# Second expert layer in four quarters of the array: three bursts of four 64x64 products

## Chip, cores and metric

The kernel runs on one core of a Trainium2 chip. The metric is device time in microseconds (us). The core has five engines that run their own instruction streams and meet at semaphores: TensorE (PE, with its weight loads as PEld), VectorE (DVE), ScalarE (ACT), GpSimd (POOL) and SyncE (SP), which starts transfers.

## What is computed

An audio tower over `x` of 32 x 750 x 64: a depthwise convolution with batch normalisation and PReLU, one block of a linear attention, and a mixture of six experts with two chosen per token. The change touches the middle of the experts:

```python
expert_logits = jax.nn.softmax(rh @ router_w2 + router_b2, axis=-1)
top_w, top_i = jax.lax.top_k(expert_logits, TOP_K)
routing_weights = jax.nn.softmax(top_w, axis=-1)
h1 = jax.nn.relu(jnp.einsum('bsd,edh->bseh', features, expert_w1) + expert_b1)
h2 = jax.nn.relu(jnp.einsum('bseh,ehf->bsef', h1, expert_w2) + expert_b2)
expert_out = jnp.einsum('bsef,efo->bseo', h2, expert_w3) + expert_b3
sel = jnp.take_along_axis(expert_out, top_i[:, :, :, None], axis=2)
combined = jnp.sum(sel * routing_weights[..., None], axis=2)
```

All six experts are computed for all tokens; the gates are zero for those not chosen. D, H and the width of an expert are 64.

## The kernel before

The 32 batches go through in 16 pairs, each with 2 x 375 tokens. A pair takes five stages, and the program is a software pipeline: step `s` runs stage F (front, pair s), A (keys, values, queries, pair s-1), B_ (attention, pair s-2), M (router and first expert layer, pair s-3) and N (second and third expert layer, pair s-4) together, each engine in an order written out by hand in its `step` function. Steps 0 to 5 are peeled, steps 6 to 15 are a loop of two steps, and steps 16 to 19 are peeled again. Stage N runs in steps 4 to 19, once for each of the 16 pairs.

The experts stand in pairs `j` (J = 3): the two experts of a pair lie on partitions 0 to 63 and 64 to 127 of `e1`, `e2` and `e2g`. `w2[:, j, :]` is a 128x128 weight with one expert's 64x64 block in the upper left, the other's in the lower right, and zeros in the other two quarters. `expert2(n, i)` (L394) is one product of fp32 for `j = i // 2` and batch `b = i % 2`, 375 columns, into PSUM bank `bh[i % 2]`; ScalarE's `relu2(n, i)` (L696, the ACTIVATE at L685) empties that bank into `e2`. So the two banks alternate: product `i` waits for relu `i - 2`. The six products of a step stand at four places of the PE order: 0 and 1 at the start, 2 between the two groups of transposes at L371, 3 behind the router's first layer (`router_hidden`), 4 between `spread` 1 and the averaging product L592, and 5 behind `spread` 2. Both groups of transposes at L371 write the bank `bl`: first pair m's (`hl2`), emptied by DVE at L1056 into `l2`, then pair a's (`hl1`), emptied by ACT at L783 into `l1`. L592 writes the bank `bs`, out of which DVE reads the logits at L927 and L931.

`spread` (L404) copies the gates to 64 partitions each with the 0/1 weights `pick`; `gated` (L909, DVE) multiplies `e2` by them into `e2g`; `third_layers` (L472) applies `w3`. The first expert layer (`expert1`, L382) uses the same two banks `bh`; its first product of a step, in bank 0, waits for `relu2(n, 4)`.

Each fp32 product shows in the trace as two weight loads and two MATMULs, one pair after the other, so the 96 products of the second layer are 192 MATMULs of L401.

Of the kernel before, what the change touches and what calls it, by code (L numbers as in the profile page):

```python
# [6 lines left out]
F16 = mybir.dt.float16  # L7
ALU = mybir.AluOpType
ACT = mybir.ActivationFunctionType
# [35 lines left out]
def audio_tower(nc, x, w, const, out, E, H, RH, TAPS):  # L45
# [15 lines left out]
    NT = 3  # L61
# [13 lines left out]
    with ExitStack() as ctx:  # L75
# [6 lines left out]
        def sem(name):  # L82
# [7 lines left out]
        pick_in = sb("pick_in", [4 * E, J, 128])  # L90
        pick = sb("pick", [128, J, 128], F16)
        rank_in = sb("rank_in", [128, E + 2])
# [13 lines left out]
        w2 = sb("w2", [128, J, 128])  # L106
        w3 = sb("w3", [128, J, C])
        b3 = sb("b3", [4 * E, C])
# [8 lines left out]
        b1 = cols[:, TAPS + 6:TAPS + 6 + J]  # L117
        b2 = cols[:, TAPS + 6 + J:TAPS + 6 + 2 * J]
        br1 = cols[0:RH, TAPS + 6 + 2 * J:]
# [88 lines left out]
        E1P, E1A = Count(sem("expert1_product"), 2 * J), Count(sem("expert1_relu"), 2 * J)  # L208
        E2P, E2A = Count(sem("expert2_product"), 2 * J), Count(sem("expert2_relu"), 2 * J)
        GP, GA = Count(sem("gates_spread"), 2 * J), Count(sem("gated"), 2 * J)  # L210
# [6 lines left out]
            (pick_in[:, :, :], const["pick"]), (b3[:, :], w["b3"]), (rank_in[:, :], const["rank"]),  # L217
            (wr2_in[:, :], w["wr2"]), (w2[:, :, :], w["w2"]), (w3[:, :, :], w["w3"]),
        ]
# [145 lines left out]
        def _(pe):  # L365
# [27 lines left out]

            def expert2(n, i):  # L394
                j, b = i // 2, i % 2

                if i < 2:
                    pe.wait_ge(E1A.sem, E1A.at(2 * J - 1 + i, n))
                else:
                    pe.wait_ge(E2A.sem, E2A.at(i - 1, n))  # L400
                nc.tensor.matmul(bh[i % 2][:, 0:T], w2[:, j, :], e1[:, j, b * NT:(b + 1) * NT, :],  # L401
                                 start=True, stop=True).then_inc(E2P.sem, 1)

            def spread(n, slot, A, M, i):  # L404
                j, b = i // 2, i % 2
                if i >= 2:
                    pe.wait_ge(GA.sem, GA.at(i - 1, n))
                elif A:

                    pe.wait_ge(KE.sem, KE.at(2 * i + 2, n + 3))  # L410
                elif M:
                    pe.wait_ge(RA.sem, RA.at(i + 1, n + 1))
                elif worked(n - 1):
                    pe.wait_ge(GA.sem, GA.at(2 * J - 1 + i, n - 1))
                if i == 0:
                    pe.wait_ge(RT.sem, RT.at("copy", n))
                nc.tensor.matmul(bk[i % 2][:, 0:T], pick[:, j, :],  # L417
                                 gateT[:, slot, b * NT:(b + 1) * NT, :],
                                 start=True, stop=True).then_inc(GP.sem, 1)
# [52 lines left out]
            def third_layers(n, slot, B_, half):  # L472

                pe.wait_ge(GA.sem, GA.at(2 * J - 1 + half, n))
                if half == 0:

                    if B_:
                        pe.wait_ge(AT.sem, AT.at("scaled", n + 2))
                    elif worked(n - 1):
                        pe.wait_ge(EO.sem, EO.at("copy", n - 1))  # L480
                for g in range(half * NT, (half + 1) * NT):
                    dst = bt[0:TP, g * C:(g + 1) * C]
                    nc.tensor.matmul(dst, gateT[:, slot, g, :], b3_parts[:, :],
                                     start=True, stop=False)
                    for j in range(J):
                        i = nc.tensor.matmul(dst, e2g[:, j, g, :], w3[:, j, :],  # L486
                                             start=False, stop=j == J - 1)
                i.then_inc(EO.sem, 1)

            def step(s, slot, at_work):  # L490
# [8 lines left out]
                if N:  # L499
                    expert2(n, 0)  # L500
                    expert2(n, 1)

                    pe.wait_ge(RT.sem, RT.at("low", n))

                    if worked(b):
                        pe.wait_ge(L1.sem, L1.at("copy", b))
                    else:
                        pe.wait_ge(L2.sem, L2.at("copy", n))
                    for g in range(G):
                        i = nc.tensor.transpose(bl[:, g * TE:g * TE + TP],  # L510
                                                gate_wide[:, g * GATES:g * GATES + 128],
                                                ident16[0:TP, 0:TP])
                    i.then_inc(RT.sem, 1)
# [26 lines left out]
                if M:  # L540
# [6 lines left out]
                    turn_split(bl, hl2, L2)  # L547
                if N:
                    expert2(n, 2)
                if A:  # L550
# [9 lines left out]
                if N:  # L560
                    expert2(n, 3)
                if A:
# [18 lines left out]
                if N:  # L581
                    spread(n, slot, A, M, 1)
                    expert2(n, 4)
                if F:
# [9 lines left out]
                if N:  # L594
                    spread(n, slot, A, M, 2)
                    expert2(n, 5)
                if B_:
# [73 lines left out]
        def _(act):  # L671
# [9 lines left out]

            def expert_relu(P_, A_, dst, bias, pair, i):
                j, b = i // 2, i % 2
                act.wait_ge(P_.sem, P_.at(i + 1, pair))
                nc.scalar.activation(dst[:, j, b * NT:(b + 1) * NT, :],  # L685
                                     bh[i % 2][:, 0:T].rearrange("p (j t) -> p j t", j=NT),
                                     ACT.Relu, bias=bias[:, j:j + 1]).then_inc(A_.sem, 1)

            def relu1(m, i):
                if i == 0:  # L690

                    if worked(m - 1):
                        act.wait_ge(E2P.sem, E2P.at(2 * J, m - 1))
                expert_relu(E1P, E1A, e1, b1, m, i)

            def relu2(n, i):  # L696
                if i == 0:

                    if worked(n - 1):
                        act.wait_ge(GA.sem, GA.at(2 * J, n - 1))  # L700
                expert_relu(E2P, E2A, e2, b2, n, i)

# [46 lines left out]
            def step(s, slot, at_work):  # L749
# [57 lines left out]
                if S:  # L807
                    act.wait_ge(s_w, 16 * len(weight_loads))
                    nc.scalar.activation(ident16[:, :], ident, ACT.Copy)
                    nc.scalar.activation(pick[0:GATES, :, :], pick_in[:, :, :], ACT.Copy)  # L810
                    nc.scalar.activation(wr2[0:RH + 1, :], wr2_in[:, :], ACT.Copy)
                    act.wait_ge(HALF.sem, HALF.at("kept", 0))
                    nc.scalar.activation(b3_hi[:, :], b3[:, :], ACT.Copy).then_inc(HALF.sem, 1)
# [57 lines left out]
        def _(dve):  # L871
# [8 lines left out]
            V.memset(kv_bias[:, :, :], 0.0).then_inc(s_fill, 1)  # L880
            V.memset(pick[:, :, :], 0.0).then_inc(s_fill, 1)
            V.memset(b3_parts[:, :], 0.0).then_inc(s_fill, 1)
# [472 lines left out]
```

## Time and profile before

| | us |
|---|---|
| median of 3 runs | 407.31 (407.22 to 407.48) |
| the profiled execution | 407.97 |
| its span, first to last instruction | 406.1 |
| PE busy in it | 355.6 (88%) |
| DVE busy | 296.2 (73%) |
| ACT busy | 279.5 (69%) |
| POOL busy | 160.4 (39%) |

The span lies 1.9 us under the profiled execution's own time. A PE row's start is when the MATMUL began; its end is modelled and overlaps the start of the next, so the distance between starts is what one costs in a row of them. In the timeline several equal instructions in a row stand as one row (x4).

### The profile page before, as it was taken

Reading aid. Unit: us, or ns where it says so; the run is one execution under the profiler, and the core shown is the slowest. Engines: PE = TensorE matmul, PEld = TensorE weight load, DVE = VectorE, ACT = ScalarE, POOL = GpSimd, SP = SyncE. Lnnn points to the kernel's source line nnn. Section 1 sums busy time; section 2 is a strip of 40 time slices with the busy share of each in tenths; the row PEclk is TensorE's granted clock in tenths of the full one; section 3 lists DMA queues with packets and bytes.
Section 4 is the critical chain, followed back from the end, with each engine's and each line's share of the span. In section 5 each row is a group of like instructions: output and inputs, shape, how many; then the busy total and the mean of one; then the engine's idle time right before and its main releaser. Section 6 shows DMA issues by size and latency. Waiting matters only on the chain.

```text
span 406.1 us, 9479 instructions
## 1 busy us (share of the span) xinstructions
PE 355.6 (88%) x2678; PEld 285.0 (70%) x2678; DVE 296.2 (73%) x1158; ACT 279.5 (69%) x583; POOL 160.4 (39%) x165
## 2 busy tenths in 40 slices
PE   0436787999999999999999999999999999999994
PEld 0324575767878787868687878787877787777564
DVE  5445466678787888889797978887888886757540
ACT  1355446597787878787878787879696967646540
POOL 0040425161717172635354453536271718062100
PEclk9999555699999999999999999999999999999998
DMA  5112101000110102020202020202020000000000
GB/s 124 45 34 43 24 16 38 2 1 2 30 30 24 36 19 42 6 51 2 54 0 57 0 57 0 57 0 57 0 52 5 19 0 21 2 19 2 19 21 21
DMA packets 29437, 10.44 MB, mean 26 GB/s; under 512 B 24814, under 2 KB 29286, under 8 KB 29414
## 3 DMA queue, kind: packets, MB, share of 16 engines
q1 hardware_dynamic: 28866, 9.86, 10.4%
q10 hardware_dynamic: 548, 0.30, 0.3%
q8 instruction: 11, 0.18, 0.2%
q14 instruction: 12, 0.10, 0.1%
HBM read 7.09 MB, written 3.07 MB: 25 GB/s over the span
## 4 chain that ended last, share of the span: by engine, by line
PE 77%; DVE 7%; ACT 6%; issue 4%; DMA 2%; POOL 1%; SPq 0%; POOLq 0%; ACTq 0%; DVEq 0%
PE bt L486 16%; PE bh L401 11%; PE bt L537 6%; PE bs L578 5%; PE bs L632 5%; PE bh L379 4%; PE bh L380 4%; PE bx L653 4%; PE bl L371 4%; PE bx L424 3%; PE bk L417 3%; ACT e L685 2%; DVE kk L1105 2%; DMA x_in<-x_dram 2%; PE bk L455 2%
## 5 line engine op out<-in xcount | busy, mean ns | idle before, releaser
L685 ACT ACTIVATE e<-bh,cols 128x375 f32<-128x375 f32 x192 | 101.0, 571 | 5.3 <-PE bh L380 2.2
L401 PE MATMUL bh<-e,w 128*128 128x375 f32 x192 | 74.7, 485 | 0.1
L486 PE MATMUL bt<-w,e2g 128*125 128x64 f32 x576 | 72.6, 277 | 0.0
L486 PEld LDWEIGHTS bt<-w,e2g 128*125 128x125 f32 x576 | 69.1, 189 | 0.6
L917 DVE TENSOR_TENSOR e2g<-e,bk 128x375 f32<-128x375 f32 x96 | 51.8, 542 | 6.6 <-PE bk L417 4.7
L326 POOL TENSOR_TENSOR bn<-bn,minus_half 128x1 f32<-128x1 f32 x16 | 8.9, 558 | 85.7 <-DVE bn L1126 85.7
L905 DVE SCALAR_TENSOR_TENSOR y<-xT,cols,y 128x375 f32<-128x375 f32 x64 | 38.9, 607 | 4.6 <-ACT y L774 2.9
L379 PE MATMUL bh<-l,stack_hi 128*128 128x375 f16 x96 | 31.7, 331 | 8.7 <-ACT e L685 8.6
L336 POOL TENSOR_TENSOR kn<-kn,minus_half 64x2 f32<-64x2 f32 x16 | 11.1, 697 | 69.2 <-DVE kn L1228 69.2
L401 PEld LDWEIGHTS bh<-e,w 128*128 128x128 f32 x192 | 32.5, 190 | 6.3 <-issue 0.7
L424 PE MATMUL bx<-const_in,x_in 125*128 125x125 f32 x96 | 18.8, 312 | 17.9 <-DMA x_in<-x_dram 10.4
L711 ACT ACTIVATE xT<-bx 128x375 f32<-128x375 f32 x32 | 26.9, 840 | 9.2 <-PE bx L424 9.0
L380 PE MATMUL bh<-l,stack_lo 128*128 128x375 f16 x96 | 31.6, 330 | 0.0
L343 POOL TENSOR_TENSOR ln<-ln,minus_half 125x6 f32<-125x6 f32 x16 | 26.6, 1660 | 12.8 <-DVE ln L1250 12.7
L417 PE MATMUL bk<-gateT,pick 128*128 128x375 f16 x96 | 30.7, 323 | 0.8 <-DVE e2g L917 0.8
L312 POOL TENSOR_TENSOR att_v<-att,v 125x384 f32<-125x384 f32 x16 | 14.9, 930 | 32.8 <-DVE att L1066 32.8
L632 PEld LDWEIGHTS bs<-v,kk 125*128 125x128 f32 x192 | 26.1, 211 | 2.0 <-issue 1.1
L632 PE MATMUL bs<-v,kk 125*128 125x65 f32 x192 | 26.2, 291 | 0.7 <-DVE bn L1126 0.7
L424 PEld LDWEIGHTS bx<-const_in,x_in 125*128 125x128 f32 x96 | 12.0, 164 | 20.8 <-issue 13.5
L359 POOL TENSOR_TENSOR y_out<-y_out,e_out 125x384 f32<-125x384 f32 x16 | 17.0, 1061 | 23.8 <-ACT e_out L865 23.8
L537 PE MATMUL bt<-kvn,q 128*125 128x65 f32 x192 | 25.3, 286 | 0.0
L537 PEld LDWEIGHTS bt<-kvn,q 128*125 128x125 f32 x192 | 24.7, 207 | 0.0
(159 smaller groups left out, 886.2 us busy)
## 6 DMA issues: line engine op xcount, KB each, us to landing
x_in<-x_dram SPq DMA_DIRECT2D x32, 187.5 KB
out_dram<-y_out SPq DMA_DIRECT2D x32, 93.8 KB
stack<-stack_dram SPq DMA_DIRECT2D x1, 336.0 KB
const_in<-squares_const SPq DMA_DIRECT2D x1, 192.0 KB, 2.4
w<-w_dram ACTq DMA_DIRECT2D x1, 192.0 KB
w<-w_dram SPq DMA_DIRECT2D x1, 96.0 KB
head<-head_dram ACTq DMA_DIRECT2D x1, 48.2 KB
pick_in<-pick_const ACTq DMA_DIRECT2D x1, 36.0 KB
```

Of the source, the lines that this page charges most:

```text
L379: nc.tensor.matmul(dst, stack_hi[:, col:col + n], rhs, start=True, stop=False)
L380: return nc.tensor.matmul(dst, stack_lo[:, col:col + n], rhs, start=False, stop=True)
L401: nc.tensor.matmul(bh[i % 2][:, 0:T], w2[:, j, :], e1[:, j, b * NT:(b + 1) * NT, :], start=True, stop=True).then_inc(E2P.sem, 1)
L417: nc.tensor.matmul(bk[i % 2][:, 0:T], pick[:, j, :], gateT[:, slot, b * NT:(b + 1) * NT, :], start=True, stop=True).then_inc(GP.sem, 1)
L424: i = nc.tensor.transpose(bx[:, j * TP:(j + 1) * TP], x_in[:, slot, half * NX // 2 + j, :, :].rearrange("p b c -> p (b c)"), ident[0:TP, 0 ...
L486: i = nc.tensor.matmul(dst, e2g[:, j, g, :], w3[:, j, :], start=False, stop=j == J - 1)
L537: i = nc.tensor.matmul(bt[0:TP, g * (C + 1):(g + 1) * (C + 1)], q2[:, g, :], kvn[:, g // NT, :], start=True, stop=True)
L632: i = nc.tensor.matmul(bs[:, h_ * (C + 1):(h_ + 1) * (C + 1)], kk[:, g, :, :], v1[:, 1 - slot, g, :], start=j == 0, stop=j == NT - 1)
L685: nc.scalar.activation(dst[:, j, b * NT:(b + 1) * NT, :], bh[i % 2][:, 0:T].rearrange("p (j t) -> p j t", j=NT), ACT.Relu, bias=bias[:, j: ...
L711: nc.scalar.activation(dst[:, half * NX // 2:(half + 1) * NX // 2, :], bx[:, 0:T].rearrange("p (j t) -> p j t", j=NX // 2), ACT.Copy).then ...
L905: V.scalar_tensor_tensor(out=y[:, :], in0=xT[:, k:k + 2 * T:2], scalar=conv_w[:, k:k + 1], in1=y[:, :], op0=ALU.mult, op1=ALU.add).then_in ...
L917: V.tensor_tensor(e2g[:, j, b * NT:(b + 1) * NT, :], e2[:, j, b * NT:(b + 1) * NT, :], bk[i % 2][:, 0:T].rearrange("p (j t) -> p j t", j=N ...
```

## The change

`expert2` is now called three times a step, once for each pair of experts `j`. A call is four products of 64 rows by 64 columns, each in a quarter of the array: for batch 0, the two experts in the upper left and lower right quarter into bank 0; for batch 1, in the lower left and upper right quarter into bank 1, so that there the two experts come out on exchanged partitions. The relus, the gates' weights and the third layer's weights for batch 1 use a second copy with the halves exchanged (`b2`, `pick`, `w3` get a second index). The burst waits until both banks are free, and its last product alone signals; both relus of a pair wait for that signal.

```diff
-            def expert2(n, i):
-                j, b = i // 2, i % 2
-
-                if i < 2:
-                    pe.wait_ge(E1A.sem, E1A.at(2 * J - 1 + i, n))
+            def expert2(n, j):
+
+                if j == 0:
+                    pe.wait_ge(E1A.sem, E1A.at(2 * J, n))
                 else:
-                    pe.wait_ge(E2A.sem, E2A.at(i - 1, n))
-                nc.tensor.matmul(bh[i % 2][:, 0:T], w2[:, j, :], e1[:, j, b * NT:(b + 1) * NT, :],
-                                 start=True, stop=True).then_inc(E2P.sem, 1)
+                    pe.wait_ge(E2A.sem, E2A.at(2 * j, n))
+                pe.sem_inc(carrier)
+                for b, low in ((0, 0), (0, 1), (1, 1), (1, 0)):
+                    rows, cols_ = (bass.ds(C * low, C), bass.ds(C * (low ^ b), C))
+                    i = nc.tensor.matmul(bh[b][cols_, 0:T], w2[rows, j, C * low:C * (low + 1)],
+                                         e1[rows, j, b * NT:(b + 1) * NT, :],
+                                         start=True, stop=True)
+                i.then_inc(E2P.sem, 1)
...
-                nc.tensor.matmul(bk[i % 2][:, 0:T], pick[:, j, :],
+                nc.tensor.matmul(bk[i % 2][:, 0:T], pick[:, b, j, :],
...
-                        i = nc.tensor.matmul(dst, e2g[:, j, g, :], w3[:, j, :],
+                        i = nc.tensor.matmul(dst, e2g[:, j, g, :], w3[:, half, j, :],
...
-                act.wait_ge(P_.sem, P_.at(i + 1, pair))
+                act.wait_ge(P_.sem, P_.at(count, pair))
...
-                expert_relu(E2P, E2A, e2, b2, n, i)
+                expert_relu(E2P, i // 2 + 1, E2A, e2, b2[:, i % 2, i // 2:i // 2 + 1], n, i)
...
-            (wr2_in[:, :], w["wr2"]), (w2[:, :, :], w["w2"]), (w3[:, :, :], w["w3"]),
+            (wr2_in[:, :], w["wr2"]), (w2[:, :, :], w["w2"]), (w3[:, 0, :, :], w["w3"]),
+            (w3[0:C, 1, :, :], w["w3"][C:2 * C]), (w3[C:2 * C, 1, :, :], w["w3"][0:C]),
+            (b2[:, 0, :], w["cols"][:, B2:B2 + J]),
+            (b2[0:C, 1, :], w["cols"][C:2 * C, B2:B2 + J]),
+            (b2[C:2 * C, 1, :], w["cols"][0:C, B2:B2 + J]),
...
-                    nc.scalar.activation(pick[0:GATES, :, :], pick_in[:, :, :], ACT.Copy)
+                    nc.scalar.activation(pick[0:GATES, 0, :, :], pick_in[:, :, :], ACT.Copy)
+                    nc.scalar.activation(pick[0:GATES, 1, :, 0:C], pick_in[:, :, C:2 * C], ACT.Copy)
+                    nc.scalar.activation(pick[0:GATES, 1, :, C:2 * C], pick_in[:, :, 0:C], ACT.Copy)
```

The three calls stand where products 0, 3 and 5 stood. PE's order of MATMULs, first place: the two groups of transposes (`bl<-ident,hl`), the router's first layer (`bk<-l,stack`) and the queries (`bx<-l,stack`), before:

```order
L371 MATMUL bl<-ident,hl 128x125 x6
L401 MATMUL bh<-e,w 128x375
L371 MATMUL bl<-ident,hl 128x125 x6
L379 MATMUL bk<-l,stack_hi 128x375
L380 MATMUL bk<-l,stack_lo 128x375
L379 MATMUL bk<-l,stack_hi 128x375
L380 MATMUL bk<-l,stack_lo 128x375
L401 MATMUL bh<-e,w 128x375
L379 MATMUL bx<-l,stack_hi 128x375
```

and now (the same code has other line numbers: L371 is L376, L379 is L384, L401 is L408):

```order
L376 MATMUL bl<-ident,hl 128x125 x12
L384 MATMUL bk<-l,stack_hi 128x375
L385 MATMUL bk<-l,stack_lo 128x375
L384 MATMUL bk<-l,stack_hi 128x375
L385 MATMUL bk<-l,stack_lo 128x375
L408 MATMUL bh<-e,w 64x375 x4
L384 MATMUL bx<-l,stack_hi 128x375
```

No product stands between the two groups of transposes any more; the burst of four stands in the place of product 3. Second place on PE: from the logits (L578) to the first expert layer's first product (`bh<-l,stack`), before:

```order
L578 MATMUL bs<-wr,rh 125x6 x6
L417 MATMUL bk<-gateT,pick 128x375
L401 MATMUL bh<-e,w 128x375
L592 MATMUL bs<-bn,const_in 128x1
L417 MATMUL bk<-gateT,pick 128x375
L401 MATMUL bh<-e,w 128x375
L605 MATMUL bx<-const_in,hb 125x128 x3
L379 MATMUL bh<-l,stack_hi 128x375
```

and now (L417 is L426, L592 is L597, L605 is L610):

```order
L584 MATMUL bs<-wr,rh 125x6 x6
L426 MATMUL bk<-gateT,pick 128x375
L597 MATMUL bs<-bn,const_in 128x1
L426 MATMUL bk<-gateT,pick 128x375
L408 MATMUL bh<-e,w 64x375 x4
L610 MATMUL bx<-const_in,hb 125x128 x3
L384 MATMUL bh<-l,stack_hi 128x375
```

No product stands between `spread` 1 and the averaging product any more; the burst of four stands in the place of product 5.

## Rows read from the trace of the kernel before

**Rows 1.** Page: busy us and instructions, clock in tenths, the chain's engines.

```profile
PE 355.6 (88%) x2678; PEld 285.0 (70%) x2678; DVE 296.2 (73%) x1158; ACT 279.5 (69%) x583; POOL 160.4 (39%) x165
...
PEclk9999555699999999999999999999999999999998
...
PE 77%; DVE 7%; ACT 6%; issue 4%; DMA 2%; POOL 1%; SPq 0%; POOLq 0%; ACTq 0%; DVEq 0%
```

**Rows 2.** Timeline of PE, one step: start, us, engine, line, tiles, count [idle before].

```profile
211.30 1.43 PE L401 MATMUL bh<-e,w 128*128 128x375 f32 x4
212.57 0.49 PE L510 MATMUL bl<-ident,gate 125*128 125x125 f16 x6
...
214.49 0.49 PE L371 MATMUL bl<-ident,hl 125*128 125x125 f16 x6
214.82 0.85 PE L401 MATMUL bh<-e,w 128*128 128x375 f32 x2
215.63 0.50 PE L371 MATMUL bl<-ident,hl 125*128 125x125 f16 x6
...
216.61 0.79 PE L401 MATMUL bh<-e,w 128*128 128x375 f32 x2
217.24 0.32 PE L379 MATMUL bx<-l,stack_hi 128*128 128x375 f16 x1
...
220.59 0.79 PE L401 MATMUL bh<-e,w 128*128 128x375 f32 x2
221.22 0.28 PE L592 MATMUL bs<-bn,const_in 128*128 128x1 f32 x2
221.36 0.32 PE L417 MATMUL bk<-gateT,pick 128*128 128x375 f16 x1
221.52 0.79 PE L401 MATMUL bh<-e,w 128*128 128x375 f32 x2
...
223.30 0.32 PE L379 MATMUL bh<-l,stack_hi 128*128 128x375 f16 x1 [0.66 <-ACT e L685]
```

**Rows 3.** Waits over the span: who <- for whom: us in total, times, longest.

```profile
PEld bl L371 <- DVE l L1056: 5.6, 10, 0.6
...
PEld bs L592 <- DVE rt L931: 3.1, 10, 0.3
```

**Rows 4.** Timeline of DVE in the same step.

```profile
215.02 0.55 DVE L1056 COPY l<-bl 128x750 f16<-128x750 f16 x1 [0.17 <-PE bl L371]
...
220.84 0.20 DVE L931 TENSOR_TENSOR rt<-bs,rs 125x36 f32<-125x36 f32 x1
```

**Rows 5.** Timeline of ACT in the same step.

```profile
212.78 0.56 ACT L685 ACTIVATE e<-bh,cols 128x375 f32<-128x375 f32 x1
...
222.60 1.02 ACT L685 ACTIVATE e<-bh,cols 128x375 f32<-128x375 f32 x2
```

**Rows 6.** Timeline of POOL in the same step.

```profile
212.95 1.12 POOL L301 TENSOR_TENSOR hl<-t,hl 125x384 f16<-125x384 f32 x1
```

**Rows 7.** Groups by line: weight loads of the third layer: busy us, mean ns.

```profile
L486 PEld LDWEIGHTS bt<-w,e2g 128*125 128x125 f32 x576 | 69.1, 189 | 0.6
```

**Rows 8.** Timeline of PE in the setup, where 64-row products follow 128-row ones.

```profile
12.24 0.89 PE L424 MATMUL bx<-const_in,x_in 125*128 125x125 f32 x3 [1.00 <-ACT xT L711]
13.06 0.69 PE L520 MATMUL bh<-head 64*128 64x64 f32 x2
13.67 0.37 PE L521 MATMUL bh<-head 64*1 64x64 f32 x2
```

**Rows 9.** Timeline of PEld in the same stretch.

```profile
13.05 0.50 PEld L520 LDWEIGHTS bh<-head 64*128 64x128 f32 x2 [0.32 <-issue]
13.67 0.08 PEld L521 LDWEIGHTS bh<-head 64*1 64x1 f32 x2
```

**Rows 10.** Timeline of all engines in the setup: a weight's issue, ACT's wait.

```profile
7.79 0.30 SPq L259 DMA_DIRECT2D b<-b_dram  x1
...
20.34 0.26 ACT L813 ACTIVATE b_hi<-b 24x64 f16<-24x64 f32 x1 [4.88 <-DVE b_kept L1133]
```

More of the change, by code:

```diff
@@ L90, in audio_tower @@
         pick_in = sb("pick_in", [4 * E, J, 128])
-        pick = sb("pick", [128, J, 128], F16)
+        pick = sb("pick", [128, 2, J, 128], F16)
         rank_in = sb("rank_in", [128, E + 2])
@@ L106, in audio_tower @@
         w2 = sb("w2", [128, J, 128])
-        w3 = sb("w3", [128, J, C])
+        w3 = sb("w3", [128, 2, J, C])
         b3 = sb("b3", [4 * E, C])
@@ L117, in audio_tower @@
         b1 = cols[:, TAPS + 6:TAPS + 6 + J]
-        b2 = cols[:, TAPS + 6 + J:TAPS + 6 + 2 * J]
+        B2 = TAPS + 6 + J
+        b2 = sb("b2", [128, 2, J])
         br1 = cols[0:RH, TAPS + 6 + 2 * J:]
@@ L208, in audio_tower @@
         E1P, E1A = Count(sem("expert1_product"), 2 * J), Count(sem("expert1_relu"), 2 * J)
-        E2P, E2A = Count(sem("expert2_product"), 2 * J), Count(sem("expert2_relu"), 2 * J)
+        E2P, E2A = Count(sem("expert2_product"), J), Count(sem("expert2_relu"), 2 * J)
         GP, GA = Count(sem("gates_spread"), 2 * J), Count(sem("gated"), 2 * J)
@@ L500, in step @@
                     expert2(n, 0)
-                    expert2(n, 1)
                     pe.wait_ge(RT.sem, RT.at("low", n))
@@ L547, in step @@
                     turn_split(bl, hl2, L2)
-                if N:
-                    expert2(n, 2)
                 if A:
@@ L560, in step @@
                 if N:
-                    expert2(n, 3)
+                    expert2(n, 1)
                 if A:
@@ L582, in step @@
                     spread(n, slot, A, M, 1)
-                    expert2(n, 4)
                 if F:
@@ L595, in step @@
                     spread(n, slot, A, M, 2)
-                    expert2(n, 5)
+                    expert2(n, 2)
                 if B_:
@@ L680, in _, with expert_relu @@
             act.wait_ge(s_c, 32)
-            def expert_relu(P_, A_, dst, bias, pair, i):
+            def expert_relu(P_, count, A_, dst, bias, pair, i):
                 j, b = i // 2, i % 2
-                act.wait_ge(P_.sem, P_.at(i + 1, pair))
+                act.wait_ge(P_.sem, P_.at(count, pair))
                 nc.scalar.activation(dst[:, j, b * NT:(b + 1) * NT, :],
                                      bh[i % 2][:, 0:T].rearrange("p (j t) -> p j t", j=NT),
-                                     ACT.Relu, bias=bias[:, j:j + 1]).then_inc(A_.sem, 1)
+                                     ACT.Relu, bias=bias).then_inc(A_.sem, 1)
             def relu1(m, i):
@@ L692, in relu1 @@
                     if worked(m - 1):
-                        act.wait_ge(E2P.sem, E2P.at(2 * J, m - 1))
-                expert_relu(E1P, E1A, e1, b1, m, i)
+                        act.wait_ge(E2P.sem, E2P.at(J, m - 1))
+                expert_relu(E1P, i + 1, E1A, e1, b1[:, i // 2:i // 2 + 1], m, i)
             def relu2(n, i):
@@ L880, in _ @@
             V.memset(kv_bias[:, :, :], 0.0).then_inc(s_fill, 1)
-            V.memset(pick[:, :, :], 0.0).then_inc(s_fill, 1)
+            V.memset(pick[:, :, :, :], 0.0).then_inc(s_fill, 1)
             V.memset(b3_parts[:, :], 0.0).then_inc(s_fill, 1)
```

## The prediction

> **What bounds the kernel now.** I read the page first: PE is busy 88% of the span and holds 77% of the chain that ended last, DVE and ACT hold 7% and 6%, and the clock row stands at its full level from a quarter of the span on [rows 1]. So PE's own order is the thing to read, one step of it. There the second layer's product has a price: four MATMULs of L401 begin at 211.30 and the next instruction at 212.57, so one costs 1.27 / 4 = 0.3175 us and a product (two MATMULs) 0.635 us [rows 2]. From a MATMUL's start to its result it takes longer: the row of four lasts 1.43, less three distances of 0.3175, that is 0.478 us [rows 2]. Six products a step are 3.81 us, and 16 steps 61 us of PE.
>
> The second thing to read is what these products cover. Product 2 begins at 214.82, right behind the transposes of 214.49, and the second group of transposes at 215.63 [rows 2]; that group needs bank bl empty, and DVE's copy out of it runs 215.02 to 215.57 [rows 4]. The wait for that copy is there even now, ten times [rows 3]. So the 0.81 us between 214.82 and 215.63 belong to the copy; product 2 only fills them. Product 4 likewise stands between spread 1 and the averaging product L592, which waits for DVE's L931, ten times too [rows 3]; L931 ends at 221.04 [rows 4], and 0.06 us later (the distance from the copy's end to the transposes) PE could go on at 221.10. Without product 4 PE would be there at 220.59 [rows 2]. The third place is behind product 5: PE idles 0.66 us until 223.30 for relu2(4), which begins at 222.60 [rows 2, 5].
>
> **The change part by part.** Let B be what a burst of four 64x64 products costs on PE, with both changes of the array's layout around it. No 64x64 product in four quarters stands in the trace, so B is bounded by these rows.
>
> Inside the burst the order is high and low half of the first product, high and low half of the second, and so on: eight MATMULs of 375 columns. The low half must wait until the high half has left the same quarter: 0.3175 us. What the trace shows is that a MATMUL is recorded as begun only when the one before it has let go; nothing is seen to queue past that point, all starts of a row are one distance apart [rows 2]. If the start order also holds across quarters, the second product's high half goes beside the first's low half, but its own low half waits again: the burst takes 5 distances (first high; then three times a low half beside the next high half; last low), 5 x 0.3175 = 1.59 us. The lower end is full overlap, 2 distances or 0.635 us; the upper end is one after the other, 8 distances or 2.54 us. I take 5, since it is nearest to how starts stand in the rows. The Trainium skill says, in "TensorE: Matmul & The Clock Gate", section "What overlaps and what doesn't", that MATMULs start and end strictly in program order, which by itself gives the same 5; no run here shows it for quarters.
>
> A change of layout has one place in the trace, in the setup. The weight load of L520 (64 rows) begins at 13.05, 0.08 us before the end of the 128-row MATMULs in front of it (12.24 + 0.89 = 13.13); L521's begins at 13.67, 0.08 before the end of L520's (13.06 + 0.69 = 13.75) [rows 8, 9]. In an ordinary row the next MATMUL begins 0.16 before the end of the last (211.30 + 1.43 = 212.73 against 212.57) [rows 2], its weights loaded by then. So a change holds PE up by at least 0.08 us and some of a weight load; I take 0.10, with ends 0.05 and 0.25 (0.08 and a load of 128 columns, at most 0.12 since 576 of them took 69.1 us [rows 7], and a little for the order of queue and semaphores). Two for each burst: B = 1.59 + 0.20 = 1.79 us, between 1.69 and 2.09. The Trainium skill, page "TensorEngine Tiling (Array Packing)", section "Key Properties", says that changing the tiling mode drains the engine; the two rows agree, with 0.08 us each.
>
> Per step then:
> 1. Products 0 and 1 become a burst: 1.79 - 1.27 = +0.52. Stages behind it shift with it.
> 2. Product 2 goes, product 3 becomes a burst. The 0.81 us stay as idle time, and the burst takes the place of 0.63 (216.61 to 217.24 [rows 2]): +1.16.
> 3. Products 4 and 5 become a burst behind spread 2. L592 begins at 221.10 and, with 0.14 for it and 0.16 for spread 2 (starts 221.22, 221.36, 221.52 [rows 2]), the burst at 221.40. Its last MATMUL begins 0.10 + 4 x 0.3175 later and has its result 0.478 after that: 223.25. The relu follows 0.05 later, as it does at 212.78 behind 212.73 [rows 2, 5]: 223.30 where it was 222.60. PE waits for it, so +0.70.
>
> Sum +2.38 us a step, 16 steps: +38 us. The steps without a front (16 to 19) lose less in part 3 where L592 is missing and more where the relu was not waited for; I leave them at the same price. The profiled execution would go from 407.97 to 446, the median from 407.31 to 445.4. With the ends of the layout change: 0.42 + 1.06 + 0.65 = 2.13 a step, or 0.82 + 1.46 + 0.85 = 3.13, so 441 to 457; if one of the three places hides its loss in slack that I don't see (the least, 10 us), 431.
>
> At nothing: both relus of a pair now start behind the whole burst, but relus 0 and 1 and 2 and 3 are not what PE waits for next, and part 3 has relu 4. The doubled tables leave shapes and counts of spread and third layer alone. Five more weight transfers, at about 0.30 us of issue each [rows 10], stand in the setup ahead of L520, which begins without a visible wait for weights; the second load of x on SP's queue moves by two issues. The two added copies on ACT stand ahead of L813, before which ACT idles 4.88 us [rows 10]. If none of that cover held it would be 1.5 us, once.
>
> **The rivals.**
>
> A, faster: all four quarters run side by side. Then B = 0.635 + 0.20 = 0.835. Part 1 could gain 0.435, but the transposes of 214.49 wait for POOL's L301, which ends at 214.07 [rows 6] and is tied to the step's start; with the 0.06 they can't begin before 214.13, so at most 0.36. Part 2 costs +0.205. In part 3 the result is there at 222.30, before the relu's 222.60: nothing gained or lost. Sum -0.155 a step, -2.5 us: 404.8. With free changes of layout, -0.36 x 16 = -5.8: 401.5, which is the most this change can give. Against it: eight weight loads of 64 columns pass first; at half of 0.12 each, six or seven of them put the last product off by 0.40 us. Then B = 1.235, parts -0.04, +0.60 and +0.15: 418.8. It decides at 2B = 1.27 + 0.63: a burst under 0.95 us makes the kernel faster. For it speaks that the products are independent and use separate rows, columns and banks. The Trainium skill, "TensorE: Matmul & The Clock Gate", section "Measured speedup vs the span model", gives one matmul's duration and about 4 ns for each further tile, which would be this rival; what no run here shows is whether that holds for products of two MATMULs each.
>
> B, much slower: the quarters don't overlap. Burst 8 x 0.3175 + 0.20 = 2.74; parts +1.47, +2.11, +1.65, sum 5.23, +84 us: 491. For it: nothing in this trace overlaps two MATMULs beyond the modelled ends. Against it: then separate quarters would bring nothing at all.
>
> C, two by two: both halves of two products together, four distances, B = 1.47: parts +0.20, +0.84, and +0.38 for a result 0.32 earlier than in the forecast. Sum 1.42, +23 us: 430.
>
> **How the numbers follow.** Five distances 0.47; A 0.35 (of that 0.25 faster, 0.05 within 0.2%, 0.05 slower through the weight loads); B 0.12; C 0.06. 0.2%, or 0.8 us, is about what a measurement of this kernel can tell from no change. Faster 0.25, same 0.05, slower 0.70. The likeliest is 445 us, with a range of its own from 431 to 457. Down to 401 the range takes in A and C, and only B is left out: 401 to 457.
>
> **What would show it.** In the new trace the MATMULs of a burst: starts at 0, 0.32, 0.32, 0.64, 0.64, 0.95, 0.95, 1.27 us say five distances; all within 0.35 us say A; eight starts 0.32 apart say B. The gap from the first transposes (L376) to the second should be near 0.8 us of idle PE, and a wait of L597 for DVE about 0.5 us. The wait ahead of the first expert layer should be as before in A, and longer in the forecast. I would be wrong most easily if a quarter takes its second MATMUL into a queue of its own, so that the low half doesn't hold up the next product, or if the layout changes cost far more or less than 0.10.

## The result, and the profile after

| | before | changed |
|---|---|---|
| median of 4 runs, us | 407.39 (407.22 to 407.75) | 421.4 (416.98 to 424.88) |
| span of the profiled execution | 406.1 | 421.4 |

The changed kernel is slower: ratio 1.026 (1.021 to 1.031). Its four runs took 416.98, 419.24, 423.57 and 424.88 us; the ratio goes by the two quicker ones, and the one that was traced is that of 423.57.

The page of the changed kernel (PE's busy time and share, the clock in tenths over 40 slices, the chain's engines), to be held against [rows 1]:

```profile
PE 360.3 (86%) x2870; PEld 276.9 (66%) x2870; DVE 295.9 (70%) x1158; ACT 281.6 (67%) x585; POOL 159.2 (38%) x165
...
PEclk9999999695875989999999899999899999999998
...
issue 34%; PE 31%; POOL 21%; DVE 5%; ACT 5%; DMA 2%; POOLq 1%; SPq 0%; DVEq 0%; ACTq 0%
```

PE has less to stream and yet is busy longer. The clock row points to why: before, the clock stood at its full level from 83 to 404 us; now it falls five times in between. The chain's shares can't be read as easily. PE holds 31% of it instead of 77%, but a third is "issue", time in which the engine waited for nothing that the profile shows, and run e1 below has nearly the same shares (PE 30%, issue 33%) in a kernel that is 10 us quicker.

One step at full clock, the timeline of PE (start, us, engine, line, tiles, count [idle before]), answers to [rows 2]. L408 was L401, L376 was L371, L384 was L379, L597 was L592, L426 was L417:

```profile
202.40 0.49 PE L433 MATMUL bx<-const_in,x_in 125*128 125x125 f32 x3
202.82 0.86 PE L408 MATMUL bh<-e,w 64*64 64x375 f32 x8
203.61 0.50 PE L518 MATMUL bl<-ident,gate 125*128 125x125 f16 x6
...
205.59 0.49 PE L376 MATMUL bl<-ident,hl 125*128 125x125 f16 x6
206.73 0.50 PE L376 MATMUL bl<-ident,hl 125*128 125x125 f16 x6 [0.65 <-DVE l L1063]
...
207.81 0.86 PE L408 MATMUL bh<-e,w 64*64 64x375 f32 x8
208.60 0.33 PE L384 MATMUL bx<-l,stack_hi 128*128 128x375 f16 x1
...
212.46 0.38 PE L597 MATMUL bs<-bn,const_in 128*128 128x1 f32 x2 [0.34 <-DVE rt L938]
212.70 0.32 PE L426 MATMUL bk<-gateT,pick 128*128 128x375 f16 x1
212.95 0.86 PE L408 MATMUL bh<-e,w 64*64 64x375 f32 x8
...
214.58 0.33 PE L384 MATMUL bh<-l,stack_hi 128*128 128x375 f16 x1 [0.25 <-ACT e L690]
...
223.82 0.86 PE L408 MATMUL bh<-e,w 64*64 64x375 f32 x8
```

A burst of four products holds PE for 0.79 us (202.82 to 203.61), where two full products took 1.27. The three MATMULs of L433 ahead of it begin 0.11 us apart, so without the change of layout it would have begun at 202.73: 0.09 us more. With that the prediction's B, the cost of a burst with both changes of layout, is 0.88. The two places that lost their cover stand idle, 0.65 and 0.34 us, for the copy L1063 (L1056 before) and for L938 (L931 before). From burst to burst this step takes 21.00 us. Before, a step took 21.13: the row here below and 221.22 in [rows 2] are the same instruction one step apart.

```profile
200.09 0.28 PE L592 MATMUL bs<-bn,const_in 128*128 128x1 f32 x2
```

So in this step the change gains 0.13 us. It is one of the best: the six of steps 7 to 14 that ran at full clock took 21.00 to 21.31 us, 21.11 on average, so on average nearly nothing is gained. In the longer ones PE waits for ACT's copy of x (L716), which the shorter first burst no longer covers, as in the weight loads of the step that takes 21.31:

```profile
182.82 0.30 PEld L433 LDWEIGHTS bx<-const_in,x_in 125*128 125x128 f32 x3 [0.19 <-ACT xT L716]
```

The loss is in other steps. The one behind 223.82 took 22.42 us; this is its third burst and what follows:

```profile
233.69 0.38 PE L597 MATMUL bs<-bn,const_in 128*128 128x1 f32 x2 [0.34 <-DVE rt L938]
233.93 0.32 PE L426 MATMUL bk<-gateT,pick 128*128 128x375 f16 x1
234.18 1.04 PE L408 MATMUL bh<-e,w 64*64 64x375 f32 x8
235.15 1.00 PE L610 MATMUL bx<-const_in,hb 128*125 128x128 f32 x3
235.95 0.52 PE L384 MATMUL bh<-l,stack_hi 128*128 128x375 f16 x1
236.26 0.52 PE L385 MATMUL bh<-l,stack_lo 128*128 128x375 f16 x1
```

From within the third burst on a MATMUL takes twice its time: 0.31 us from L384 to L385 where it is 0.16. The view by stretches (us, busy us and count of PE, PEld, DVE, ACT, POOL, granted clock, DMA) names the clock:

```profile
94.90:108.30 13.40, 13.21 (x59) 11.01 (x59) 7.47 (x41) 6.23 (x13) 2.81 (x3) 0.50 0.00 0
108.50:122.00 13.50, 12.31 (x121) 9.09 (x121) 9.31 (x30) 10.67 (x24) 6.76 (x7) 1.00 0.18 44
122.20:135.60 13.40, 13.21 (x59) 11.01 (x59) 7.46 (x41) 6.23 (x13) 2.81 (x3) 0.50 0.01 2
149.50:152.70 3.20, 3.08 (x14) 2.15 (x13) 2.46 (x12) 2.78 (x5) 0.56 (x1) 0.50 0.00 0
152.90:234.60 81.70, 77.01 (x702) 59.89 (x701) 68.67 (x268) 64.76 (x137) 39.08 (x39) 1.00 0.12 29
234.80:238.00 3.20, 3.20 (x15) 2.15 (x12) 1.84 (x10) 2.91 (x7) 0.56 (x1) 0.50 0.00 0
299.70:302.90 3.20, 3.16 (x15) 2.22 (x13) 2.46 (x12) 2.86 (x5) 0.56 (x1) 0.50 0.00 0
```

There are five stretches at 1.2 GHz (granted 0.50) instead of 2.4, two long and three short. The five steps they fall into took 27.47, 27.31, 22.39, 22.42 and 22.34 us. Over 21.13 that is 6.3 + 6.2 + 1.3 + 1.3 + 1.2 = 16.3 us, and the spans differ by 15.3; all the rest of the program comes to 1.0 us less than before. Each of the five stretches begins 0.5 to 1.2 us after the start of a third burst. The other eleven steps of stage N pass through the same place without one.

### The profile page after: what moved, and what is told of

It reads as the page before. It is cut to its first block, busy times and chain, and to the rows that moved or that the text cites. A ratio compares the mean times of both kernels' runs of the same rounds, so it can differ in the third digit from the quotient of the medians.

```text
span 421.4 us, 9908 instructions
## 1 busy us (share of the span) xinstructions
PE 360.3 (86%) x2870; PEld 276.9 (66%) x2870; DVE 295.9 (70%) x1158; ACT 281.6 (67%) x585; POOL 159.2 (38%) x165
## 4 chain that ended last, share of the span: by engine, by line
issue 34%; PE 31%; POOL 21%; DVE 5%; ACT 5%; DMA 2%; POOLq 1%; SPq 0%; DVEq 0%; ACTq 0%
PE bt L495 7%; POOL ln L348 3%; POOL at L314 3%; POOL hl L306 3%; POOL ln L355 2%; PE bh L408 2%; PE bx L658 2%; POOL y_out L364 2%; PE bh L384 2%; PE bs L637 2%; POOL hl L310 2%; PE bh L385 2%; PE bt L545 2%; POOL bn L331 2%; PE bs L584 2%
## 5 line engine op out<-in xcount | busy, mean ns | idle before, releaser
L495 PE MATMUL bt<-w,e2g 128*125 128x64 f32 x576 | 76.7, 287 | 0.0
L495 PEld LDWEIGHTS bt<-w,e2g 128*125 128x125 f32 x576 | 73.3, 199 | 0.9
L690 ACT ACTIVATE e<-bh,cols 128x375 f32<-128x375 f32 x96 | 50.8, 572 | 8.0 <-PE bh L385 7.6
L690 ACT ACTIVATE e<-bh,b 128x375 f32<-128x375 f32 x96 | 50.9, 573 | 3.7 <-PE bh L408 3.4
L408 PE MATMUL bh<-e,w 64*64 64x375 f32 x384 | 41.5, 502 | 1.3 <-ACT e L690 1.3
L384 PE MATMUL bh<-l,stack_hi 128*128 128x375 f16 x96 | 35.2, 367 | 4.5 <-ACT e L690 4.2
L385 PE MATMUL bh<-l,stack_lo 128*128 128x375 f16 x96 | 35.2, 367 | 0.0
L433 PE MATMUL bx<-const_in,x_in 125*128 125x125 f32 x96 | 19.3, 317 | 17.2 <-DMA x_in<-x_dram 9.3
L426 PE MATMUL bk<-gateT,pick 128*128 128x375 f16 x96 | 32.3, 345 | 1.5 <-DVE e2g L924 1.5
L637 PEld LDWEIGHTS bs<-v,kk 125*128 125x128 f32 x192 | 30.9, 243 | 2.5 <-issue 2.0
L348 POOL TENSOR_TENSOR ln<-ln,minus_half 125x6 f32<-125x6 f32 x16 | 26.4, 1653 | 13.2 <-DVE ln L1257 13.1
L716 ACT ACTIVATE xT<-bx 128x375 f32<-128x375 f32 x32 | 26.9, 842 | 6.5 <-PE bx L433 6.3
L637 PE MATMUL bs<-v,kk 125*128 125x65 f32 x192 | 30.3, 321 | 0.7 <-DVE bn L1133 0.7
L376 PE MATMUL bl<-ident,hl 125*128 125x125 f16 x192 | 17.2, 230 | 12.6 <-DVE l L1063 9.6
L355 POOL TENSOR_TENSOR ln<-ln,minus_half 125x6 f32<-125x6 f32 x16 | 21.9, 1369 | 13.6 <-DVE ln L1283 13.5
L364 POOL TENSOR_TENSOR y_out<-y_out,e_out 125x384 f32<-125x384 f32 x16 | 16.6, 1036 | 26.9 <-ACT e_out L872 26.9
L433 PEld LDWEIGHTS bx<-const_in,x_in 125*128 125x128 f32 x96 | 12.0, 165 | 20.7 <-issue 12.7
```

Source lines behind the costliest of these rows:

```text
L348: nc.gpsimd.tensor_tensor(ln2[:, 6, :], ln2[:, 5, :], minus_half[0:TP, :], ALU.pow).then_inc(L2.sem, 1)
L355: nc.gpsimd.tensor_tensor(ln1[:, 2, :], ln1[:, 1, :], minus_half[0:TP, :], ALU.pow).then_inc(L1.sem, 1)
L384: nc.tensor.matmul(dst, stack_hi[:, col:col + n], rhs, start=True, stop=False)
L385: return nc.tensor.matmul(dst, stack_lo[:, col:col + n], rhs, start=False, stop=True)
L408: i = nc.tensor.matmul(bh[b][cols_, 0:T], w2[rows, j, C * low:C * (low + 1)], e1[rows, j, b * NT:(b + 1) * NT, :], start=True, stop=True)
L426: nc.tensor.matmul(bk[i % 2][:, 0:T], pick[:, b, j, :], gateT[:, slot, b * NT:(b + 1) * NT, :], start=True, stop=True).then_inc(GP.sem, 1)
```

## The experiments

Each ran beside the kernel before on its chip, whose median there was 407.7 to 408.1 us (single runs 406.3 to 411.6). One execution of each is traced, so a clock row or a stretch tells of that execution.

**e1: idle time filled.** Two full products, overwritten by the next burst, where products 2 and 4 stood:

```diff
+            def filler(n, j):
+                pe.wait_ge(E2A.sem, E2A.at(2 * j - 1, n))
+                nc.tensor.matmul(bh[0][:, 0:T], w2[:, j, :], e1[:, j, 0:NT, :],
+                                 start=True, stop=True)
...
                     turn_split(bl, hl2, L2)
+                if N:
+                    filler(n, 1)
...
                     spread(n, slot, A, M, 1)
+                    filler(n, 2)
```

> The changed kernel plus two idle fillers: one full 128x128 fp32 product (0.635 us, its result is overwritten by the next burst) between the two groups of transposes L376 and one between spread 1 and the averaging product, where products 2 and 4 stood. Nothing else differs, the quarter bursts stay. Theory 'idle': the lower clock of the changed kernel comes from PE standing idle there; then the granted clock stays at its full level from about 83 us on, a step is 21.0 to 21.1 us and the kernel takes 404 to 407 us, although PE does more. Theory 'quarters': the quarter products themselves bring the clock down; then the low stretches come back and it takes 415 to 425 us.

410.85 us, ratio 1.006 (1.002 to 1.009), 10.5 us under the changed kernel though PE does 1.27 us more a step, and 4 us over the forecast of "idle". Stretches of e1, as above:

```profile
84.00:404.00 320.00, 310.09 (x2692) 232.74 (x2690) 251.02 (x987) 238.91 (x508) 136.64 (x139) 1.00 0.09 22
```

The clock stands at 1.00 from 84 to 404 us, with all bursts in quarters. The steps of the loop are 21.0 to 21.3 us, as in the full-clock steps of the changed kernel; the last three steps, 16.6 us where the changed kernel has 16.0, pay for the fillers. So the lower clock is the loss.

**e2: idle time in the same places without quarters.** Products 2 and 4 are cut to one column, so part of the second expert layer is left out.

```diff
             def expert2(n, i):
...
+                if i in (2, 4):
+                    nc.tensor.matmul(bh[0][:, 0:1], w2[:, j, :], e1[:, j, 0, 0:1],
+                                     start=True, stop=True).then_inc(E2P.sem, 1)
+                    return
```

> The kernel before with full 128x128 products, but products 2 and 4 of each step are cut from 375 columns to one, so that PE idles in the same two places (this leaves out part of the second expert layer). No quarters anywhere. Theory 'idle': the clock falls in stretches after 83 us and the kernel gets slower by leaving work out: 412 to 425 us. Theory 'quarters': the clock stays full, steps stay at 21.1 us since the two waits bound those places: 405 to 408 us.

407.47 us, ratio 0.998 (0.995 to 1.001). PE idles in both places, for the copy (L1060 here) and for L935 (L931 before), and the clock stays:

```profile
215.50 0.50 PE L371 MATMUL bl<-ident,hl 125*128 125x125 f16 x6 [0.47 <-DVE l L1060]
...
220.97 0.38 PE L596 MATMUL bs<-bn,const_in 128*128 128x1 f32 x2 [0.23 <-DVE rt L935]
```

```profile
83.00:403.00 320.00, 293.45 (x2439) 245.17 (x2436) 250.67 (x989) 239.67 (x511) 139.21 (x140) 1.00 0.09 22
```

"Idle" alone falls, though these idle times are shorter than the 0.65 and 0.34 us of the changed kernel; e3 below has those. The run also shows part of the prediction's working: two of six products less and nothing gained, as both places belong to DVE. And it holds a close pair: one full product behind `spread` 2, 0.635 us of PE, kept the clock where the burst of 0.79 us lost it.

**e3: full products at the bursts' places.** Products 2 and 3, and 4 and 5, moved together.

> The kernel before with its six full products standing in pairs where the bursts of the changed kernel stand; no quarters. It takes the cover from the same two places. By the arithmetic of the prediction with B = 1.27: 0 + 0.63 + about 0.28 us a step, 22.0 us, 420 to 423 us at full clock. Theory 'idle': there is as much idle time as in the changed kernel but more work around it, so some low stretches come on top, 424 to 435 us. Theory 'quarters': no low stretch after 83 us, 418 to 423 us.

420.1 us, ratio 1.025 (1.017 to 1.033). Here most of the loss is plain order. L590 (L592 before) comes every 21.77 us and waits the same 0.34 us as in the changed kernel, the transposes wait the same 0.65, and the clock stays full from 84 to 409 us:

```profile
204.22 0.38 PE L590 MATMUL bs<-bn,const_in 128*128 128x1 f32 x2 [0.34 <-DVE rt L930]
...
219.89 0.50 PE L371 MATMUL bl<-ident,hl 125*128 125x125 f16 x6 [0.65 <-DVE l L1055]
...
225.99 0.38 PE L590 MATMUL bs<-bn,const_in 128*128 128x1 f32 x2 [0.34 <-DVE rt L930]
```

```profile
PEclk9999565699999999999999999999999999999995
```

So the same idle times with full products do not bring the clock down. Moving the products costs 21.77 - 21.13 = 0.64 us a step, and the quarters give back 21.77 - 21.11 = 0.66 on average. Both kernels come out near 420 us, this one by longer steps at full clock, the changed one by the stretches at the lower clock.

**e4 and e5: one filler each.** The first of e1's fillers alone (e4), the second alone (e5).

> The changed kernel with one idle filler alone: the full 128x128 product between the two groups of transposes L376 (0.635 us of the 0.65 to 0.81 us idle there). Three theories after the first runs. 'Idle' (standing idle lowers the clock) fell, since the kernel before with the same idle places kept its clock. 'Amount': what counts is how much PE streams per step, whatever its shape (bursts stream 1.9 us where six full products streamed 3.8); one filler gives back a quarter to a third, so low stretches are fewer than in the changed kernel, 407 to 418 us. 'Quarters': quarter products count for less than full ones of the same time; also some low stretches with one filler, 407 to 418 us. This run shows how much filling is enough; with the clock full throughout it is 405 to 409 us.

> The changed kernel with the other filler alone: the full product between spread 1 and the averaging product, where 0.34 us are idle, so L597 comes about 0.3 us later, which nothing may notice. Amount and quarters: some low stretches, 407 to 420 us; if the fillers are interchangeable the same number as with the first one alone.

e4: 418.07 us; e5: 412.72 us. Clock rows of the two pages, e4 first:

```profile
PEclk9998555699989999989999999899999959999998
```

```profile
PEclk9998555699999999999999999999999999999995
```

The fillers are not alike. The one in the larger gap (0.65 us) leaves four low stretches behind 84 us; the one in the smaller gap, ahead of the averaging product (L597 in the changed kernel), leaves none until 400 us, where the last step then runs at the low level. Which place is filled matters more than how much idle time: the one that helps stands just ahead of the third burst, where the clock falls.

**e6: as little streaming, in full products.** Products 1, 2 and 4 cut to one column, e2's edit with `(1, 2, 4)`; products 0, 3 and 5 stay.

> The kernel before with products 1, 2 and 4 of each step cut from 375 columns to one (part of the second expert layer is left out). There remain three full 128x128 products a step, 1.9 us of streaming, at the places of the changed kernel's three bursts, which stream 1.9 us in quarters. By the arithmetic a step shrinks to 20.8 us (the transposes wait for POOL's L301), 402 us at full clock. 'Amount': the same streaming time as the changed kernel, so the same low stretches after 83 us: 408 to 420 us. 'Quarters': full products keep the clock: 400 to 404 us.

405.85 us median, but 403.24 to 415.05 over ten runs; the profile, of a run of 405.71, holds one low stretch behind 85 us, of 3.4 us at 374. Two of the ten took 412 and 415; no trace shows why. Part of the second layer is left out here too. Full products of about the same streaming time mostly keep the clock that quarter products lose. The run speaks for "quarters" more than for "amount" and settles nothing by itself.

**e8 to e10: which burst.** In e8 and e10 the third burst is two full products again, in e8 at their old places, in e10 both behind `spread` 2; in e9 only the third burst is in quarters. The edit for e8 (relus, gates and third weights then use the plain copies for that pair):

```diff
                     spread(n, slot, A, M, 1)
+                    full2(n, 4)
...
                     spread(n, slot, A, M, 2)
-                    expert2(n, 2)
+                    full2(n, 5)
```

> The changed kernel with its third burst taken back: products 4 and 5 are full 128x128 products at their old places, the first two bursts stay in quarters at their new places. The low stretches of the changed kernel all begin about 11 us into a step, right behind the third burst, where narrow products (L584, six columns), the wait of L597 and its one column stand in a row. Theory 'stretch': the clock is lost in that stretch alone, because the third burst no longer fills it; then the clock stays full after 83 us, a step is 21.0 us and the kernel takes 404 to 408 us. Theory 'sum': what counts is the streaming over the whole step; then with two bursts of three still in quarters low stretches remain, 408 to 418 us.

> The other half of the pair: the kernel before with products 0 to 3 full at their old places and only the third burst in quarters behind spread 2. By the arithmetic nothing moves at full clock (step 21.1 us). Theory 'stretch': the low stretches come as in the changed kernel, 412 to 424 us. Theory 'sum': with four full products of six the clock holds, 406 to 409 us.

> The first two bursts in quarters, products 4 and 5 full and both behind spread 2, where the third burst stands; the idle time in front of L597 stays open. If the idle time there is what costs the clock, low stretches as in the changed kernel: 412 to 424 us. If it is the missing streaming of full products in that stretch (1.27 us full against 0.79 in quarters), the clock holds: step 21.0 to 21.3, 404 to 409 us.

e8: 408.73 us, ratio 1.000 (0.996 to 1.004). e9: 418.69 us (412.83 to 421.62), with every run above all of the kernel before. e10: 412.62 us (407.87 to 413.89), 1.007 (1.003 to 1.012). One burst of the three is enough: e9 has four full products a step and loses the clock as the changed kernel does. Its five low stretches between 83 and 409 us all begin 0.8 to 1.2 us after the start of the burst. Its PE timeline, then its stretches:

```profile
115.45 0.86 PE L409 MATMUL bh<-e,w 64*64 64x375 f32 x8
```

```profile
82.60:116.50 33.90, 32.39 (x267) 24.55 (x266) 26.95 (x99) 28.22 (x62) 16.66 (x17) 1.00 0.07 18
116.70:130.20 13.50, 13.32 (x60) 11.08 (x59) 7.57 (x42) 6.32 (x14) 2.80 (x3) 0.50 0.01 2
```

With the other two in quarters and this one full, and with the same idle times of 0.65 and 0.34 us as the changed kernel, the traced run of e10 has none between 83 and 403 us:

```profile
83.00:403.00 320.00, 297.18 (x2568) 232.36 (x2565) 251.36 (x988) 240.71 (x511) 138.64 (x140) 1.00 0.09 22
```

So "sum" does not account for the loss: the stretch around the third burst does. e10 is the weaker witness: its traced execution took 408.44 us, but seven of the ten took more than 411, and what those lost no trace shows. e8's profile has two low stretches, both behind the loop (342 and 379 us).

**e12: the third burst twice.** `expert2` runs its four products two times for `j = 2`.

> The changed kernel whose third burst is issued twice in a row, the second time over the same result: about 1.4 us of quarter products behind spread 2, as long as the pair of full products of the run with products 4 and 5 behind spread 2 (1.27 us), which kept the clock. The relu that PE waits for comes about 0.4 us later: step 21.3 to 21.5 us at full clock, 410 to 413 us. Theory 'length': the third burst cost the clock because it is short (0.79 us); doubled it keeps it, 410 to 413 us. Theory 'quarters': quarter products count for less than full ones of the same time, and the low stretches stay: 417 to 430 us.

422.3 us (419.31 to 434.42). Clock row of its page:

```profile
PEclk9999966999999999989998999999999999997599
```

The trace has two short low stretches and a long one late, where the changed kernel's had five, and its steps at full clock take 21.56 us and more, as the burst is longer. "Length" alone, which forecast 410 to 413 us and no low stretch, falls: 1.42 us of quarter products (201.63 to 203.05) do not keep the clock where the 1.27 us of e10's full ones did in its traced run. Whether the length helps at all is not shown by one trace of each. What it is about quarter products, in this place, that lets the clock fall stays open.

**e7 and e11: a version that beats both.** e7 puts the second burst between the groups of transposes, the third ahead of L597, and `relu2(1)` ahead of the second half of the x copy. e11 is e7 with products 4 and 5 full at their old places (the second burst's old call is gone as well):

```diff
                     turn_split(bl, hl2, L2)
+                if N:
+                    expert2(n, 1)
...
                     spread(n, slot, A, M, 1)
+                    full2(n, 4)
...
                     spread(n, slot, A, M, 2)
-                    expert2(n, 2)
+                    full2(n, 5)
...
+                if N:
+                    relu2(n, 1)
                 if F:
                     copy_x(f, 1)
```

> The changed kernel with its bursts as cover: the second burst between the two groups of transposes L376 (ScalarE's relu2(1) moved ahead of the second half of the x copy so that both banks are free there), the third burst between spread 1 and the averaging product. All work is done. By the chain of first transposes, copy on DVE, second transposes, copy on ACT, the queries start 5.75 us behind the step's start instead of 6.2: a step of 20.4 to 20.6 us, 398 to 401 us at full clock. 'Amount': the streaming per step is that of the changed kernel, in a shorter step; some low stretches may stay, 400 to 412. 'Quarters': the same, since the quarter products are the same ones. If idle in single places mattered, the clock would be full.

> Candidate for a version that beats both: first burst in quarters at the start, second burst in quarters between the two groups of transposes (relu2(1) moved ahead of the x copy, as in e7), products 4 and 5 full at their old places. A step 20.8 us as in e7. Theory 'stretch': full clock after 83 us; if the last step, which ran at the lower clock in e7 (21.2 us against 15.5), also keeps it, 400 to 403 us; if not, 404 to 409. Theory 'sum': low stretches, 405 to 415.

e7: 410.31 us, ratio 1.002 (0.998 to 1.006). Its steps in the loop are 20.8 to 21.1 us, but behind 390 us the last one runs at half the clock:

```profile
83.00:390.00 307.00, 285.46 (x2576) 217.99 (x2574) 247.76 (x983) 236.24 (x507) 136.62 (x139) 1.00 0.09 23
390.20:407.00 16.80, 11.61 (x54) 8.81 (x54) 2.23 (x5) 1.53 (x3) 0.99 (x1) 0.50 0.04 14
```

e11: 404.53 us, ratio 0.989 (0.982 to 0.997): faster than both, if by 1.1% only, and each of its four runs (403.98 to 407.00) is under every run of the kernel before beside it. Its clock stays full from 84 to 400 us. Its PE timeline shows the burst in the place of the wait, and a step of 20.88 us:

```profile
209.94 0.86 PE L409 MATMUL bh<-e,w 64*64 64x375 f32 x8
...
212.82 0.49 PE L377 MATMUL bl<-ident,hl 125*128 125x125 f16 x6
213.25 0.86 PE L409 MATMUL bh<-e,w 64*64 64x375 f32 x8
214.04 0.50 PE L377 MATMUL bl<-ident,hl 125*128 125x125 f16 x6
...
230.82 0.86 PE L409 MATMUL bh<-e,w 64*64 64x375 f32 x8
```

The transposes behind the burst now wait for nothing that the view shows; a wait of 0.32 us, for ACT's copy L801, stands ahead of the queries instead.

## Why the prediction missed

It forecast 445 us, slower by 38; measured is slower by 14. That the direction came out is luck, as none of the steps that were to bring it did. Its closest number is luck too: the branch of rival A that gives 418.8 needs a burst of 1.235 us, and the burst costs 0.88.

- **"The burst takes 5 distances": wrong.** It takes about two, and B is 0.88 where 1.79 was taken. The counts by stretch of L408's MATMULs in the changed kernel (of the burst at 202.82; a MATMUL counts in every stretch it touches) show four begun in the first 0.05 us, none more in the next 0.32, and eight touching the stretch where the other four begin:

```profile
202.80:202.85 0.05, 0.03 (x4) 0.03 (x4) 1.00 0.00 0
202.85:203.17 0.32, 0.32 (x4) 0.17 (x8) 1.00 0.00 0
203.17:203.21 0.04, 0.04 (x8) 0.00 (x0) 1.00 0.00 0
```

  So four begin at once, and four more 0.37 us later. Two halves of one product use the same quarter, so the first four are taken to be one half of each product. In the full-array rows a half waits for the one before it, and the prediction carried that over: the second product's first half was to begin only when the first product's first half was through, and its own second half after that. That does not hold across quarters, and it is the way of being wrong that the prediction named as the easiest. The Trainium skill says ("TensorE: Matmul & The Clock Gate", section "The mechanism", under "What overlaps and what doesn't") that MATMULs start and end strictly in program order. The prediction's five distances do not follow from that here: the records do not name the halves, so the order in which these were issued is not shown, and starts in four and four can agree with the rule. The span model on the same page of the Trainium skill (section "Measured speedup vs the span model") gives one MATMUL's duration and about 4 ns for each further tile. The trace is close to it for each four: they begin 6 to 7 ns apart.
- **The layout change, 0.10 us:** 0.09 at the burst's start. Right.
- **The lost cover: right in place and size.** The second transposes begin 1.14 us after the first (205.59 to 206.73), of which 0.33 are the first group's own: 0.81 us, as forecast. L597 comes 0.66 after `spread` 1 (211.80 to 212.46 in the same timeline), of which 0.16 are its own: 0.50. The recorded idle of 0.65 and 0.34 us is less by the modelled ends. e3 shows the same waits without quarters.
- **The wait ahead of the first expert layer, +0.70: wrong with the burst.** It shrank, from 0.66 to 0.25 us of recorded idle.
- **Rival A's sum: near in one step, too large over all.** It gave -0.36, +0.205 and 0 a step. Measured from 202.40 to 205.59 against 210.97 to 214.49: 3.19 for 3.52, -0.33; from there to the queries 3.01 for 2.75, +0.26; then to the first expert layer 5.98 for 6.06, -0.08. In all -0.13 with the rest of the step, where it had -0.155. The steps that wait for ACT's copy of x lose most of this again, a wait that neither the forecast nor A held. Without the five low stretches the traced run would come to 423.57 - 16.3 = 407.3 us, against 407.97 for the traced run before; A had 404.8 for the median of 407.31.
- **What no step held: the clock.** Every term took the full level of [rows 1] as given, whatever PE's order. The lower clock behind the third burst is put at nothing, and it is the whole loss of the traced run (16.3 us). So the line that "a burst under 0.95 us makes the kernel faster" fell too: B is 0.88, and the kernel is slower.
- **The lower end of the range.** It takes off 10 us for a place that hides its loss, "the least". The least of the three is the first, 0.42 to 0.52 us a step, 7 to 8 us; that end should have been 433 to 434. The measured 421 lies under either.

## What to carry to other kernels

Work that is taken off TensorE may have been what kept its clock. Before a saving is priced at the full level, look at the stretch of the order around it: here the clock fell where six-column products, a wait and a one-column product stood ahead of the quarter burst, and full products in that stretch (e8, e11) kept it through the loop. A product that fills another engine's wait costs nothing, so making it shorter gains nothing (e2) and moving it away costs time (e3); price it with the wait in its place. Read the length of a step at full clock and the clock itself apart from each other: the changed kernel and e3 take the same time for different reasons.

## What was not expected of the hardware

Four fp32 products in the four quarters run side by side, first one half of each and then the other: 0.79 us for four, against 0.635 for one full product, and about 0.09 us more at the change of layout ahead of them. And a kernel whose TensorE was 86% busy, with no idle time over 0.65 us in the step shown, fell to 1.2 GHz for 3 to 14 us at a time, while full products with the same idle times (e3) kept 2.4 GHz from 84 to 409 us.
